# A graph kernel on one core: the high and the low half product of a hop go to the same 128 PSUM columns

## The diff under test

Two products of 128 columns into the same sums.

Each product of 256 columns becomes two of 128, one with the high and one with the low half of `U`, with the same 128 columns of weights; both add to the same 128 PSUM columns (hop 0: the second is 129 wide, for the count). In hops 1 and 2 one scaled addition of a block on DVE remains of two. In hop 0 the addition of the halves on DVE is gone, ACT copies the summed columns, and the bank is free when ACT has read it. `hop_drained` counts hops 1 and 2 only.

```diff
--- before.py
+++ after.py
@@ -484,7 +484,7 @@
         s_res_ready = sem("s_res_ready")
         s_stored = sem("s_stored")
         chain = {n: sem(f"chain_{n}") for n in (
-            "prep", "hop0", "hop1", "hop2", "norm", "verdict", "last", "s_set", "s_edges", "s_nodes", "s_last",
+            "prep", "hop0", "hop1", "norm", "verdict", "last", "s_set", "s_edges", "s_nodes", "s_last",
             "keys", "rows", "hot", "sort")}
 
         block = ctx.enter_context(nc.Block())
@@ -1243,15 +1243,12 @@
                 if hs is not None:
                     sort_scan(hs)
 
-            def scaled_sums(k, b, p, factor, plus, link):
-
-                ps = bank[2 * (k % 2) + p]
-                link(nc.vector.scalar_tensor_tensor(
-                    out=t1[p][:, :], in0=ps[:, D:2 * D], scalar=factor, in1=plus, op0=ALU.mult, op1=ALU.add))
+            def scaled_sums(k, b, p, factor, plus):
+
                 nc.vector.scalar_tensor_tensor(
-                    out=t2[p][:, :], in0=ps[:, 0:D], scalar=factor, in1=t1[p][:, :], op0=ALU.mult,
+                    out=t2[p][:, :], in0=bank[2 * (k % 2) + p][:, 0:D], scalar=factor, in1=plus, op0=ALU.mult,
                     op1=ALU.add).then_inc(hop_drained, 1)
-                dve.wait_ge(hop_drained, k * NB + b + 1)
+                dve.wait_ge(hop_drained, (k - 1) * NB + b + 1)
 
             def split(k, b, p, link):
                 u = blk(U[(k + 1) % 2], b)
@@ -1267,8 +1264,6 @@
                 link = chained(dve, "hop0", c * 2 + (not begin), 2 + begin)
                 if norms:
                     dve.wait_ge(inroot_ready, c + 1)
-                    nc.vector.tensor_tensor(t1[p][:, :], bank[p][:, 0:D], t1[p][:, :], ALU.add)\
-                      .then_inc(hop_drained, 1)
                     norm = nc.vector.tensor_scalar_max(nin[:, here], irt[:, here], 1.0)
                 if features:
                     if is_static(c) and c == 1:
@@ -1296,9 +1291,9 @@
                     link(norm)
 
             def hop1(b, p):
-                link = chained(dve, "hop1", b * 2, 2)
+                link = chained(dve, "hop1", b, 1)
                 dve.wait_ge(hop_psum, NB + b + 1)
-                scaled_sums(1, b, p, c1[:, bass.ds(b, 1)], blk(hx, b), link)
+                scaled_sums(1, b, p, c1[:, bass.ds(b, 1)], blk(hx, b))
                 split(1, b, p, link)
                 link()
 
@@ -1307,12 +1302,11 @@
 
                 drain, norm, product = c, c - 1, c - 3
                 if not (is_static(c) and c >= NB):
-                    link = chained(dve, "hop2", drain, 1)
                     dve.wait_ge(hop_psum, 2 * NB + drain + 1)
                     if not (is_static(c) and c < 2):
                         dve.wait_ge(x3T_psum, drain - 1)
 
-                    scaled_sums(2, drain, p, c3[:, bass.ds(drain, 1)], blk(xs, drain), link)
+                    scaled_sums(2, drain, p, c3[:, bass.ds(drain, 1)], blk(xs, drain))
                 if not (is_static(c) and c < 3):
                     dve.wait_ge(p_ready, product + 1)
                     if not (is_static(c) and c < 5):
@@ -1691,7 +1685,7 @@
                 if b == 0 and step == 3:
                     pe.wait_ge(chain["sort"], 4 * (offs_before - 1) + 1)
                 if step == 0:
-                    pe.wait_ge(hop_drained, 2 * NB + b + 1)
+                    pe.wait_ge(hop_drained, NB + b + 1)
                     if b:
                         pe.wait_ge(x3T_ready, b)
                     nc.tensor.transpose(bank[4][:, 0:P], t2[p][:, :], ident[:, :]).then_inc(x3T_psum, 1)
@@ -1761,22 +1755,26 @@
 
             def hop(k, b, p):
                 begin = is_static(b) and b == 0
-                width = 2 * D + 1 if k == 0 else 2 * D
                 if b >= 2:
-                    pe.wait_ge(hop_drained, k * NB + b - 1)
+                    if k == 0:
+                        pe.wait_ge(inroot_ready, b - 1)
+                    else:
+                        pe.wait_ge(hop_drained, (k - 1) * NB + b - 1)
                 if k == 0 and b == NB - 1:
                     pe.wait_ge(margins_set, 2)
                 for h in range(NB):
                     if begin:
                         pe.wait_ge(u_ready, k * NB + h + 1)
-                    z = nc.tensor.matmul(bank[2 * (k % 2) + p][:, 0:width],
-                                         count[:, h, b * P:(b + 1) * P], U[k % 2][:, h, 0:width],
-                                         start=h == 0, stop=h == NB - 1)
+                    for half in range(2):
+                        width = D + 1 if k == 0 and half else D
+                        z = nc.tensor.matmul(bank[2 * (k % 2) + p][:, 0:width], count[:, h, b * P:(b + 1) * P],
+                                             U[k % 2][:, h, half * D:half * D + width], start=h + half == 0,
+                                             stop=h == NB - 1 and half == 1, skip_group_check=k == 0)
                     if h == NB - 1:
                         z.then_inc(hop_psum, 1)
                     if h == (NB - 1 if k == 2 and b == 0 else NB // 2):
                         if k == 2 and b == 0:
-                            pe.wait_ge(hop_drained, 2 * NB)
+                            pe.wait_ge(hop_drained, NB)
                         sort_products(k * NB + b)
                     for after, step, later in SLOTS:
                         if k == 2 and after == h and b >= later:
@@ -2055,9 +2053,9 @@
                 if not (is_static(b) and b < 2):
                     act.wait_ge(u_ready, NB + b - 1)
                     hold(act, b)
-                nc.scalar.copy(t1[p][:, :], bank[p][:, D:2 * D])
-                nc.scalar.copy(indeg[:, bass.ds(b, 1)], bank[p][:, 2 * D:2 * D + 1])
-                nc.scalar.sqrt(irt[:, bass.ds(b, 1)], bank[p][:, 2 * D:2 * D + 1]).then_inc(inroot_ready, 1)
+                nc.scalar.copy(t1[p][:, :], bank[p][:, 0:D])
+                nc.scalar.copy(indeg[:, bass.ds(b, 1)], bank[p][:, D:D + 1])
+                nc.scalar.sqrt(irt[:, bass.ds(b, 1)], bank[p][:, D:D + 1]).then_inc(inroot_ready, 1)
 
             def copy_lists(hs, s):
                 i, t = divmod(hs, 2)
```

## The program it belongs to

```python
def _L0_gnn_ref(h, W, src, dst):
    K, ALPHA = 3, 0.5
    norm_out = jnp.clip(out_deg, 1.0, None) ** (-0.5)
    norm_in = jnp.clip(in_deg, 1.0, None) ** (-0.5)
    h0 = h
    x = h
    for _ in range(K):
        msg = (x * norm_out[:, None])[src]
        agg = jax.ops.segment_sum(msg, dst, num_segments=N)
        x = (1.0 - ALPHA) * (agg * norm_in[:, None]) + ALPHA * h0
    return x @ W.T
...
x = _layernorm(x + _L0_gnn_ref(x, L0_gnn_W, src, dst), axis=-1)
x = _layernorm(x + _L1_gnn_ref(x, edge_index, L1_gnn_W1, L1_gnn_b1, L1_gnn_W2, L1_gnn_b2, L1_gnn_gamma, L1_gnn_beta), axis=-1)
```

## Baseline

| what | value |
|---|---|
| time, median of 3 (lowest to highest) | 1122.18 us (1121.04 to 1123.58) |
| the profiled execution's own time | 1122.8 us |
| its span | 1121.1 us |
| PE busy | 947.2 us, 84%, 11292 matmuls |
| PE weight loads busy | 785.8 us, 70%, 11293 |
| DVE busy | 956.2 us, 85%, 2664 instructions |
| ACT busy | 614.6 us, 55% |
| POOL busy | 496.5 us, 44% |
| matmuls of the hops (L1772) | 1875, 236.8 us busy, mean 277 ns |

### One profiled run, no edit

One profiled execution on the slowest core, in us unless ns is written; L12 is line 12 of the kernel. 1 busy time (PEld: TensorE's weight loads), 2 busy tenths in 40 slices (PEclk: granted clock), 3 DMA queues, 4 the chain that ended last, 5 costly groups with the idle time before them and its releaser, 6 DMA issues.

```text
span 1121.1 us, 33394 instructions
## 1 busy us (share of the span) xinstructions
PE 947.2 (84%) x11292; PEld 785.8 (70%) x11293; DVE 956.2 (85%) x2664; ACT 614.6 (55%) x1523; POOL 496.5 (44%) x676
## 2 busy tenths in 40 slices
PE   4889898787889888989479999999989999989950
PEld 2888888576677767777257787877767777777740
DVE  7999999589999998987479999998878888888866
ACT  6666776512100002222267777887767767767755
POOL 1000000300101003546777777777777777777711
PEclk9999999799999999999689999999989999999975
DMA  3000000000000000111476777777767776767601
GB/s 103 1 1 0 0 0 0 1 1 3 3 2 3 3 3 18 40 45 47 121 217 204 205 219 211 221 212 216 206 191 209 212 206 200 206 207 207 184 12 49
DMA packets 77517, 117.44 MB, mean 105 GB/s; under 512 B 20489, under 2 KB 38973, under 8 KB 77373
## 3 DMA queue, kind: packets, MB, share of 16 engines
q1 hardware_dynamic: 58172, 63.13, 18.8%
q0 software_dynamic: 19200, 52.45, 16.6%
HBM read 108.66 MB, written 6.86 MB: 103 GB/s over the span
## 4 chain that ended last, share of the span: by engine, by line
DVE 37%; POOL 26%; issue 16%; PE 15%; ACT 3%; DMA 1%; SPq 1%; DVEq 1%; ACTq 0%; POOLq 0%
POOL region L889 17%; POOL U L889 6%; PE bank L1772 5%; DVE stage L995 4%; DVE hx L995 3%; DVE aggT L1192 3%; DVE stage L1158 3%; DVE aggT L1167 2%; POOL stage L889 2%; DVE aggT L995 2%; DVE stage L1179 1%; DVE t L1251 1%; ACT region L2000 1%; PE bank L1869 1%; DVE t L1249 1%
## 5 line engine op out<-in xcount | busy, mean ns | idle before, releaser
L889 POOL DMA_INDIRECT region<-src_split,region x272 | 266.2, 979 | 84.8 <-issue 81.9
L1772 PE MATMUL bank<-U,region 128*128 128x256 f16 (+1 forms) x1875 | 236.8, 277 | 3.4 <-DVE U L1135 2.1
L1772 PEld LDWEIGHTS bank<-U,region 128*128 128x128 fp8e4 x1875 | 180.6, 99 | 37.3 <-DVE U L1135 2.8
L2186 ACT CAST region<-bank 128x512 f16<-128x512 f32 x338 | 180.7, 591 | 0.0
L2036 ACT CAST region<-bank 128x500 f32 x202 | 120.0, 594 | 56.0 <-PE bank L1661 46.6
L2166 ACT ACTIVATE region<-bank 128x512 f16<-128x512 f32 x169 | 100.9, 597 | 64.6 <-PE bank L1872 59.7
L1449 DVE SCALAR_TENSOR_TENSOR region<-bank,region 128x512 f16<-128x512 f32 x169 | 116.4, 688 | 15.9 <-ACT region L2166 12.4
L1869 PE MATMUL bank<-region,xs 128*128 128x256 f16 x676 | 106.0, 281 | 18.5 <-DVE region L1449 11.5
L1433 DVE TENSOR_SCALAR region<-region,stage 128x512 f16<-128x512 f16 x338 | 108.8, 363 | 9.8 <-DMA region<-slot_rows 9.8
L889 POOL DMA_INDIRECT U<-src_split,region x96 | 93.0, 969 | 29.3 <-issue 29.3
L1881 PE MATMUL bank<-U,region 128*128 128x256 f16 x676 | 105.9, 281 | 0.0
(11 more groups left out here) (293 smaller groups left out, 2320.2 us busy)
## 6 DMA issues: line engine op xcount, KB each, us to landing
region<-slot_rows SPq DMA_DIRECT2D x169, 256.0 KB
region<-in_dst_dram SPq DMA_DIRECT2D x100, 64.0 KB
region<-src_split,region POOLq DMA_INDIRECT x272
slot_rows<-aggT SPq DMA_DIRECT2D x104, 3.2 KB
src_split<-U SPq DMA_DIRECT2D x25, 64.0 KB, 1.5
src_split<-xs SPq DMA_DIRECT2D x25, 64.0 KB, 1.5
tgt_split<-q SPq DMA_DIRECT2D x25, 64.0 KB, 1.6
region<-tgt_split SPq DMA_DIRECT2D x100, 16.0 KB
```

The source lines that it names most:

```text
L889: nc.gpsimd.indirect_dma_start(out=rows_of(n, i), out_offset=None, in_=src_split, in_offset=bass.IndirectOffsetOnAxis(ap=listed[n % LISTS] ...
L1772: z = nc.tensor.matmul(bank[2 * (k % 2) + p][:, 0:width], count[:, h, b * P:(b + 1) * P], U[k % 2][:, h, 0:width], start=h == 0, stop=h == ...
L2186: nc.scalar.copy(y_rows[u % 4][:, a, :], bank[3 + a][:, :]).then_inc(rows_copied, 1)
```

## Expected

DVE and PE are both nearly full in the hops; afterwards PE's work sets a floor. Savings of 3, 5 and 3 us in hops 0, 1 and 2, together 11 us, give 1111 us, range 1100 to 1121 us.

## Timing with the edit

Change in run time: -1.1%.

| kernel | median (lowest to highest) | ratio to before, 95% interval |
|---|---|---|
| before | 1122.88 us (1121.04 to 1123.63) | |
| after the change | 1108.88 us (1107.6 to 1113.03) | 0.9892 (0.9870 to 0.9913) |

The change makes the kernel 1.08% faster, by the ratio 12.1 us, with an interval of 9.8 to 14.6 us. The medians of four runs each differ by 14.0 us; in what follows a saving in us is one less the ratio, times 1122 us. The span of the profiled execution is 1106.0 us.

The account below looks back on a forecast made before the run.

Parts of the forecast that it names:

- 115 ns for a pair of 128 columns: PE in the hops: a pair costs 4 to 5 ns more than now, about 8 us over 1875 pairs, 2.7 us a hop.
- The rival, that twice as many loads of the fp8 weights would not hide: PE's pairs: 140 ns each, PE gains 54 us, kernel near 1155 us; chance of slower by over 0.2% is 0.11.
- hop 1's term: Hop 1: 7.4 us above its fuller engine kept gives 102 us, with DVE no longer full perhaps 100: 5 us less.
- The two others: Hop 2, bound by PE, gives 3 us through shorter waits for DVE; hop 0 gives 3 us.
- the reason given for hop 0: Hop 0: DVE also waited 7.9 us for ACT there; hop 0 gives 3 us.
- PE's work sets a floor: After the change PE is fuller everywhere, about 95 us against 89 in hop 1; only part of 26 us comes back.

## Review

### Why the prediction was right

The forecast was 1111 us with a range of 1100 to 1121 us; the kernel took 1108.88 us.

- **Main cause.** The hops were held mostly by the vector engine, and the change takes 75 of its instructions, 26 us with their chaining, out of them. With the vector engine's half of the change alone (the low half's sums not read, TensorE's products as before) the kernel was 19.0 us faster than before; TensorE's half alone (two products of 128 columns, no addition saved) was 3.1 us slower; both together 12.1 us faster. In the chain that ended last the vector engine's share fell from 37% to 27% of the span and TensorE's rose from 15% to 25%.
- **Where the time lay.** TensorE stood before the small products of the sort that lie between the hop's own, and in hop 2 before those of the node's layer, for results that the vector engine came to late. These waits fell from 38.2 to 18.3 us over the three hops. Less the 8.1 us of work that TensorE gains, that leaves 11.8 us. In hop 1 they fell from 8.7 to 1.5 us, and no wait there was for a PSUM bank to be drained.
- **What TensorE pays.** The prediction read 115 ns for a pair of 128 columns off neighbouring rows, against 111 ns for one of 256. The trace after shows 50 products in 3.04 us, 57.6 ns each, 115 ns a pair: 8 us of work in all. In the kernel's time 3.1 us of them show with the vector engine full, and 6.9 us (3.9 to 9.9) once it is relieved. The rival, that twice as many loads of the fp8 weights would not hide, is refuted: the loads' mean stayed at 99 ns and the distance of the products at 57.6 ns. The Trainium skill, in "TensorE: Matmul & The Clock Gate", section "Back-to-back issue gap", gives about 81 ns for sustained products of 128 columns with their loads; the trace does not agree. An estimate from that figure is 162 ns a pair, and 96 us more than before for 1875 pairs. The prediction took 70 ns a product for this rival, 54 us more of TensorE's work, and put its outcome near 1155 us, 33 us above before; it does not say how the one follows from the other.
- **The sum by hops.** Predicted were 3, 5 and 3 us for hops 0, 1 and 2. In single profiles the stretches fell by 3.8, 6.2 and 1.4 us. Several kernels share the same code in a hop, and that says how far a single profile can be trusted. Up to the first addition of hop 1 the changed code took 106.3, 106.7, 107.1, 108.0 and 108.0 us against 110.1; hop 1 took 87.0 and 87.1 against 93.2 twice; hop 2 took 111.4, 111.5, 111.5 and 113.0 us against 114.4 and 116.0. So hop 1's term was sized too small, 5 for 6.2 us, in part by a slip: the prediction went from a stretch of 106 us to 100 and called it 5 us. (That stretch also held some 13 us outside hop 1's 93.2.) The two others hold within their scatter, though the reason given for hop 0, that the vector engine had waited 7.9 us there for ScalarE, does not: after the change it waits 8.4 us for ScalarE before the next instruction. In the one profile the misses by hop nearly cancel in the sum. With hop 0 alone changed the kernel was 1.8 us (0.6 to 3.0) faster.
- **"PE's work sets a floor" was only half right.** The prediction had TensorE as the fuller engine everywhere after the change. It is in hop 1, 78.45 of 80 us against the vector engine's 71.84, and in hop 2, 99.06 of 106 us against 79.63, but not in the middle of hop 0, 44.10 of 50 us against 44.78. But leaving out a further subtraction, 7.5 us of the vector engine in hop 1, shortened that hop by 2.7 us, and 7.2 us more on TensorE in it lengthened it by 4.9 us in the profile and the kernel by 2.1 us. TensorE's waits for the sort's steps in hop 1 tell how much was left on either side: 1.5 us after the change, none without the further subtraction, 0.2 us with more on TensorE. So a relief of the vector engine has little left to bring there, and new work on TensorE is cheaper by what fills these waits. That the waits come from the order in which the vector engine takes the sort's steps and the hop's was seen and not varied; it is argued, not shown.
- **What was not the cause.** With TensorE in hop 0 waiting for the vector engine again, at the old place, the kernel took 1109.67 us, as with the change: the earlier release of the banks brought nothing that the times show. The granted clock in early hop 0 (0.84 before, 0.91 in the profile after) lay between 0.81 and 0.91 in profiles of the same code there, and with TensorE's half alone it was 0.79: it scatters and does not follow the change.
- **What stays open.** Why 7.2 us more on TensorE showed as 4.9 us in one profile's hop and as 2.1 us in the times (the intervals, 0.9870 to 0.9913 and 0.9894 to 0.9929, allow up to 6.6 us); 1.3 us of the 7.2 filled an earlier wait. Whether one product of 256 columns that lands on the same 128 twice would sum the halves without the 4 ns was not tried. In hop 2 TensorE's waits fell by 6.9 us and its work grew by 2.7, but the hop was shorter by only 1.4 us in one profile, and by 1.4 to 4.6 us over the profiles of the same code; why is open.

### What to carry to other kernels

A sum of two halves costs the vector engine a whole instruction (351 ns a block here) and the multiplying engine much less (25 pairs at 4.3 ns, 108 ns a block), if products of half the width follow each other at about half the distance; read that distance from a long row of such products, not from their duration. Price a relief by what the other full engine still waits for, and measure the relief: here the first 26 us of instructions off the vector engine took 19.5 us off its busy time and brought 19.0 us; the next 26 us (the split into high and low part moved to GpSimd, which was busy for 9.55 of 80 us in hop 1) took 15.4 us off it and brought 5.7 us. When two engines are close, look for work that a third, mostly idle one can take, and see what that does to the others' instructions; with that move the kernel took 1104.51 us, 0.9841 of before.

### What the runs showed of the hardware that was not expected

Doubling the weight loads raised their busy time in hop 1 from 59.84 to 75.17 of 80 us, and it still cost only 4 ns a pair: that share did not tell how near a limit the engine was. And TensorE's own busy row can hide gaps: a product of 256 columns is shown with 273 ns and one of 128 with 219 ns, while they follow each other at 111 and 58 ns, so short waits vanish in it. With the products of 256 columns kept and only the vector engine relieved, the row read 78.08 of 80 us in hop 1, as full as with pairs (78.45), though that hop took 85.3 and not 87.0 us.

Work moved to GpSimd made the vector engine's other instructions longer: in hops 0 and 1 the sort's comparisons (TENSOR_TENSOR, 128x2560 f16) took 1572 to 1578 ns in the three profiles with the split on GpSimd and 1488 to 1489 ns in all others, and single ones of GpSimd's own casts took up to 1.6 us, where their median was 0.29 us.
